# FFN weight rounding moved from VectorE's tail steps to quarter and half steps of GpSimd and ScalarE inside the scan loop

**Profiler page.** The page is one execution under the profiler, slowest core; times in us unless marked ns, Lnnn a source line. Parts: engine busy times, 40 slices in busy tenths (PEclk is TensorE's granted clock), DMA queues, the critical chain, the costliest instruction groups (busy, mean ns, idle before and its releaser), DMA issues.

```text
span 111.7 us, 1729 instructions; the slowest of 8 cores (110.0 to 111.7 us)
## 1 busy us (share of the span) xinstructions
PE 84.1 (75%) x537; PEld 50.9 (46%) x537; DVE 95.4 (85%) x155; ACT 65.4 (59%) x199; POOL 73.7 (66%) x100
## 2 busy tenths in 40 slices
PE   5979968685896499875388784974795997795960
PEld 4746845251752265421123252650782555345760
DVE  5379999999999799999999999985889979779700
ACT  4269748929978356873852633724438685345471
POOL 3504438999999856869987684399934570734751
PEclk9999999999679958999955799999999999999998
DMA  3992220000111100000000000000000000000011
GB/s 94 224 245 92 51 54 0 0 6 9 41 35 26 35 3 6 0 0 0 0 0 0 0 6 0 0 0 0 3 0 0 0 0 3 6 0 0 0 47 47
DMA packets 3081, 2.89 MB, mean 26 GB/s; under 512 B 512, under 2 KB 2688, under 8 KB 3072
## 3 DMA queue, kind: packets, MB, share of 16 engines
q1 hardware_dynamic: 3072, 2.78, 9.7%
HBM read 1.73 MB, written 0.26 MB: 18 GB/s over the span
## 4 chain that ended last, share of the span: by engine, by line
DVE 41%; POOL 20%; issue 14%; PE 12%; ACT 6%; SPq 3%; DMA 2%; POOLq 1%; DVEq 0%
DVE hh L830 12%; PE bank L1047 10%; DVE bank L822 9%; POOL pp L357 6%; SPq L297 3%; POOL rstd L367 2%; DVE bank L930 2%; POOL wn L414 2%; POOL hn L385 2%; POOL ve L365 2%; DMA du<-part 2%; DVE xsc L926 2%; DVE ham L949 1%; DVE hv L945 1%; POOL part L328 1%
## 5 line engine op out<-in xcount | busy, mean ns | idle before, releaser
L357 POOL TENSOR_TENSOR pp<-hh,crep 128x512 f32<-128x512 f32 x31 | 39.1, 1272 | 11.1 <-DVE hh L830 10.0
L830 DVE TENSOR_TENSOR_SCAN hh<-av,bank 128x512 f32<-128x512 f32 x32 | 38.5, 1207 | 0.0
L483 ACT ACTIVATE av<-bank,asc 128x255 f32<-128x255 f32 x64 | 26.5, 471 | 16.9 <-PE bank L1047 16.8
L1047 PE MATMUL bank<-du,sel 128*128 128x256 bf16 x104 | 20.4, 311 | 10.0 <-DVE hh L830 8.1
L822 DVE TENSOR_TENSOR bank<-bank,brep 128x512 f32<-128x512 f32 x32 | 21.6, 677 | 0.9 <-PE bank L1047 0.7
L1047 PEld LDWEIGHTS bank<-du,sel 128*128 128x128 bf16 x104 | 8.6, 107 | 23.6 <-DVE hh L830 13.7
L1047 PE MATMUL bank<-idle 128*128 128x512 bf16 (+1 forms) x57 | 14.4, 389 | 1.2 <-DVE idle L753 1.2
L1047 PE MATMUL bank<-pp,first 128*32 128x256 f32 x128 | 11.5, 439 | 1.5 <-DVE pp L839 1.5
L1047 PEld LDWEIGHTS bank<-idle 128*128 128x128 bf16 x57 | 6.2, 111 | 5.0 <-DVE idle L753 1.2
L1047 PE MATMUL bank<-x2T,wmix 128*128 128x128 f32 (+1 forms) x36 | 6.4, 321 | 2.1 <-ACT x2T L602 2.1
L1047 PE MATMUL bank<-part,selp 128*128 128x256 bf16 x48 | 5.7, 273 | 1.6 <-DVE hh L830 1.2
(11 more groups left out here) (165 smaller groups left out, 168.3 us busy)
## 6 DMA issues: line engine op xcount, KB each, us to landing
du<-part SPq DMA_DIRECT2D x24, 32.0 KB, 1.9
mat<-in_mats SPq DMA_DIRECT2D x1, 640.0 KB, 8.3
wq<-in_wq SPq DMA_DIRECT2D x1, 560.0 KB, 6.9
first<-in_first SPq DMA_DIRECT2D x1, 269.0 KB, 2.7
out_rows<-yo SPq DMA_DIRECT2D x4, 64.0 KB, 1.6
first<-in_first SPq DMA_DIRECT2D x1, 222.0 KB, 3.0
```

The costliest lines, as they stand in the source:

```text
L357: nc.gpsimd.tensor_tensor(seqs(pp[i % NH][:, :]), seqs(hh[i % NH][:, :]), slots(crep, i), ALU.mult).then_inc(read_g, 1)
L483: ins = nc.scalar.activation(a[:, k, 1:SEQ], dt[:, k, 1:SEQ], ACT.Exp, scale=asc[:, g:g + 1])
L830: nc.vector.tensor_tensor_scan(hh[i % NH][:, :], av[i % NB][:, :], bank[U_BANK[i % NU_BANK]][:, :], 0.0, ALU.mult, ALU.add).then_inc(state ...
L1047: return nc.tensor.matmul(o, lhsT, rhs, start=start, stop=stop, **kw)
```

**Old kernel.**

- time of the kernel: 112.97 us, median of 3 (112.74 to 113.24)
- profiled execution: 113.54 us, span of its slowest core 111.7 us, other cores 110.0 to 111.2
- loop, 9 to 68 us: VectorE idle 0.7 us before an instruction, GpSimd idle 10.0 us until a scan ended, 4.5 us until ScalarE had parts ready
- tail, 72 to 79 us, busy: VectorE 4.95, ScalarE 3.35, GpSimd 6.45, TensorE 4.12 us of 7.00
- 79 to 82.4 us, busy: VectorE 3.30, ScalarE 0.42, GpSimd 2.98, TensorE 3.33 us of 3.40
- 82.4 to 88 us, busy: VectorE 5.13, ScalarE 4.50, GpSimd 2.36, TensorE 4.21 us of 5.60
- wide weight steps on VectorE: L846 at 72.88 (0.77 us), L850 at 74.70 (0.73 us), L853 at 75.77 (1.31 us)
- the same forms elsewhere: `ve` 128x2 on GpSimd at 54.58: 0.20 us; `xsc` 128x8 on VectorE at 89.17: 0.17 us; quotient L930 128x128 at 89.61: 0.30 us
- weight steps on GpSimd: L398 128x768 1.81 us, L400 128x768 1.50 us at 80.56; L398 128x352 0.93 us, L400 128x352 0.79 us
- rsqrt steps on GpSimd in the tail: first `ve` starts at 73.01 and takes 0.68 us; last `rstd` of unit 0 ends at 77.92
- chain that ended last, shares: VectorE 41%, GpSimd 20%, TensorE 12%, ScalarE 6%

**Computes.**

```python
def fp4_quant_dequant(x):            # blocks of 16 along the last dim
    xb = x.reshape(shape[:-1] + (shape[-1] // BLOCK, BLOCK))
    scale = jnp.maximum(jnp.max(jnp.abs(xb), axis=-1, keepdims=True) / 6.0, 1e-12)
    xn = xb / scale
    idx = jnp.searchsorted(_MID, jnp.abs(xn))
    return (_GRID[idx] * jnp.sign(xn) * scale).reshape(shape)   # grid 0 0.5 1 1.5 2 3 4 6

x = _layernorm(x + ssm(x))           # h = exp(A dt) h + dt x b;  y = h c + D x
x = _layernorm(x + fourier(x))
x = _layernorm(x + time_mix(x))
gate, up = q(x) @ q(w_gate).T, q(x) @ q(w_up).T
x = _layernorm(x + q(silu(gate) * up) @ q(w_down).T)
```

**Patch.** The three wide VectorE steps are gone. The rounding now takes the form that the kernel already uses for x and h: a bf16 grid made of the square of the quotient plus a base, added to the quotient and then subtracted from. ScalarE makes the grid of the weights in two halves of 560 columns, by a Square at items 7 and 8 and an Identity with a bias at items 13 and 15. GpSimd adds it in quarters of 280 columns after items 14, 16, 17 and 18, and subtracts after items 19, 24, 26 and 28. Both pieces of `back_on_scales` keep only the multiplication by the scales, and both now stand right after the loop, ahead of `numerator(0)`. The scales of the weights and the factors of the weight copies take the rounding form's constants. The order of the other instructions is kept.

```diff
 LN_EPS = 1e-5
 K_CLAMP, K_EPS = 60.0, 1e-8
-EXP_MASK = 0x7F800000
 X_STEPS = 7
-HALF_DOWN = 1.0 - 2.0 ** -24
-MAGIC = 1.5 * 2.0 ** 22
 SQ_SCALE = (2.0 ** 22 / 6.0) ** 0.5
...
 TIE_DOWN = 1.0 + 2.0 ** -22
 VEC_QUOTIENTS = (3,)
+W_HALF, W_QUARTER = WQN // 2, WQN // 4
+W_GRIDS = {7: 0, 8: 1, 13: 2, 15: 3}
+W_SUMS = {14: 0, 16: 1, 17: 2, 18: 3}
+W_DIFFS = {19: 0, 24: 1, 26: 2, 28: 3}
...
         wdT = sb("wdT", [P, len(FCH), P])
         wn = sb("wn", [P, WQN])
-        wp = sb("wp", [P, WQN])
+        wgrid = sb("wgrid", [P, WQN], BF16)
+        base = sb("base", [P, 1])
         wam = sb("wam", [P, WQN // QB])
...
         def _(pool):
             nc.gpsimd.memset(nhalf[:, :], -0.5).then_inc(g_prep, 1)
+            nc.gpsimd.memset(base[:, :], SQ_BASE).then_inc(base_ok, 1)
             nc.gpsimd.memset(zeros[:, :], 0.0).then_inc(g_prep, 1)
...
                                         ALU.mult).then_inc(h_s[t], 1)
+            def weights_on_grid(q):
+
+                c = slice(q * W_QUARTER, (q + 1) * W_QUARTER)
+                pool.wait_ge(w_grid, 3 + q // 2)
+                nc.gpsimd.tensor_tensor(wn[:, c], wn[:, c], wgrid[:, c], ALU.add).then_inc(w_pool, 1)
+
+            def weights_rounded(q):
+
+                c = slice(q * W_QUARTER, (q + 1) * W_QUARTER)
+                pool.wait_ge(w_pool, 2 + q)
+                nc.gpsimd.tensor_tensor(wn[:, c], wgrid[:, c], wn[:, c], ALU.subtract).then_inc(w_pool, 1)
+
             def back_on_scales(begin, end):
                 c, b = slice(begin, end), slice(begin // QB, end // QB)
-                pool.wait_ge(w_steps, 6)
-                nc.gpsimd.tensor_tensor(wn[:, c], wn[:, c], wp[:, c], ALU.subtract).then_inc(w_pool, 1)
-                pool.wait_ge(w_pool, 4 if begin else 2)
+                pool.wait_ge(w_pool, 9)
                 nc.gpsimd.tensor_tensor(blocks(wq[:, c]), blocks(wn[:, c]), spread(wsc[:, b]), ALU.mult).then_inc(w_pool, 1)
...
                 if i == 9:
                     lowest(1)
+                if i in W_SUMS:
+                    weights_on_grid(W_SUMS[i])
+                if i in W_DIFFS:
+                    weights_rounded(W_DIFFS[i])
                 if i == N0 + 4:
...
                     rsqrt(1, 0, sq2, rs2)
+            back_on_scales(0, WGU)
+            back_on_scales(WGU, WQN)
             numerator(0)
...
             rsqrt(2, 0, sq3, rs3)
             rsqrt(1, 2, sq2, rs2)
-            back_on_scales(0, WGU)
             numerator(1)
...
             rsqrt(2, 1, sq3, rs3)
             rsqrt(2, 2, sq3, rs3)
-            back_on_scales(WGU, WQN)
             normalise_h(0)
...
                                               scale=cst[:, C_1MK + i:C_1MK + i + 1]), f'mix {2 * i + 1}')
+            def weights_grid(step_no):
+
+                h = step_no % 2
+                c = slice(h * W_HALF, (h + 1) * W_HALF)
+                if step_no < 2:
+                    act.wait_ge(w_pool, 1)
+                    nc.scalar.activation(wgrid[:, c], wn[:, c], ACT.Square, scale=SQ_SCALE).then_inc(w_grid, 1)
+                else:
+                    act.wait_ge(w_grid, 1 + h)
+                    act.wait_ge(base_ok, 1)
+                    nc.scalar.activation(wgrid[:, c], wgrid[:, c], ACT.Identity, bias=base[:, :]).then_inc(w_grid, 1)
+
             def gate_up_weights():
...
                 for o, b, name, n in ((wgT, UP_BANK[0], 'wgT', 5), (wuT, G_BANK[0], 'wuT', 6)):
                     act.wait_ge(p_prep, n)
-                    step(nc.scalar.activation(o[:, :], bank[b][:, 0:FF], ACT.Copy, scale=-1.0 / TIE_DOWN), name)
+                    step(nc.scalar.activation(o[:, :], bank[b][:, 0:FF], ACT.Copy, scale=TIE_DOWN ** -2), name)
...
                 for j, (_, n) in enumerate(FCH):
                     step(nc.scalar.activation(wdT[0:n, j, :], bank[A_BANK[1]][0:n, j * P:(j + 1) * P], ACT.Copy,
-                                              scale=-1.0 / TIE_DOWN), f'wdT {j}')
+                                              scale=TIE_DOWN ** -2), f'wdT {j}')
...
                     nc.scalar.preload_act_table_set("exp_and_others")
                 prep(i)
+                if i in W_GRIDS:
+                    weights_grid(W_GRIDS[i])
                 if i == N0 + 4:
...
                                         apply_absolute_value=True).then_inc(w_steps, 1)
                 dve.wait_ge(w_steps, 1)
-                nc.vector.tensor_scalar(wsc[:, :], wam[:, :], 1.0 / 6.0, 1e-12, ALU.mult, ALU.max).then_inc(w_steps, 1)
+                nc.vector.tensor_scalar(wsc[:, :], wam[:, :], TIE_DOWN / 6.0, TIE_DOWN * 1e-12, ALU.mult, ALU.max).then_inc(w_steps, 1)
                 dve.wait_ge(w_steps, 2)
...
                 nc.vector.tensor_tensor(seqs(pp[i % NH][:, :]), seqs(hh[i % NH][:, :]), slots(crep, i),
                                         ALU.mult).then_inc(read_v, 1)
-
-            def rounded_weights(step):
-
-                if step == 0:
-                    dve.wait_ge(w_pool, 1)
-                    nc.vector.tensor_single_scalar(wp[:, :].bitcast(I32), wn[:, :].bitcast(I32), EXP_MASK,
-                                                   ALU.bitwise_and).then_inc(w_steps, 1)
-                if step == 1:
-                    dve.wait_ge(w_steps, 4)
-                    nc.vector.tensor_scalar(wp[:, :], wp[:, :], 1.0, MAGIC, ALU.max, ALU.mult).then_inc(w_steps, 1)
-                if step == 2:
-                    dve.wait_ge(w_steps, 5)
-                    nc.vector.scalar_tensor_tensor(wn[:, :], wn[:, :], HALF_DOWN, wp[:, :], ALU.mult,
-                                                   ALU.add).then_inc(w_steps, 1)
-
...
             key_value_scan(0)
             inverse(0)
-            rounded_weights(0)
             time_mix(0)
             fourier_rows(1)
-            rounded_weights(1)
             fourier_rows(2)
-            rounded_weights(2)
             quantise_x(0, 0, 4)
...
             def gate_up_transposes():
-                pe.wait_ge(w_pool, 3)
+                pe.wait_ge(w_pool, 10)
                 pe.wait_ge(x3_ok, TILES_TO[0])
...
             def down_transposes():
-                pe.wait_ge(w_pool, 5)
+                pe.wait_ge(w_pool, 11)
                 pe.wait_ge(x3_ok, TILES_TO[1])
```

More of the change, by code:

```diff
@@ L8 @@
 BF16 = mybir.dt.bfloat16
-I32 = mybir.dt.int32
 ALU = mybir.AluOpType
@@ L210, in build @@
         sel_v = sem("selectors_vector"); selp_v = sem("selectors_by_part"); bc_g = sem("bc_weights_repeated"); sel_g = sem("selectors_gpsimd"); w_steps = sem("weight_quant_vector"); w_pool = sem("weight_quant_gpsimd")
+        w_grid = sem("weight_grid"); base_ok = sem("grid_base")
         z_mm = sem("dt_product"); b_mm = sem("b_product"); c_mm = sem("c_product")
```

**Estimate beforehand.** VectorE was taken to bound the loop, and a chain of short steps through VectorE, GpSimd and ScalarE the part after it. 3.65 - 1.1 - 0.4 = about 2.2 us less gave 110.8 us, range 109.2 to 112.4.

**Outcome.** Change in run time: -1.1%.

The kernel after takes 111.83 us, median of 4 runs (111.42 to 112.12), beside 113.1 us before in the same comparison: ratio 0.989, 95% interval 0.9858 to 0.9922, 1.27 us less. A second comparison on another chip gave 0.9912 (0.9875 to 0.9949). 110.8 us had been forecast, within 109.2 to 112.4. In some executions a few cores run longer at a lower granted clock; the medians of the times include these executions and the ratios leave them out, so a ratio can differ a little from the quotient of the medians.

The account below looks back on a forecast made before the run.

Parts of the forecast that it names:

- What removing the rounding brings in the tail: Tail up to the clamp of unit 1: rsqrt about 1.45 us earlier, xsc and quotient 2.2 us less, 3.65 us together.
- What the loop costs: Loop: eight GpSimd steps, 5.9 us together, mostly fit idle time, lag up to about 2 us; ScalarE's four fit its waits.
- The rival: Loop steps delay reads and scans, multiplications delay wkv: 1.5 us more than the tail returns, 114.4 us; slower by over 0.5%: 0.06.
- What the multiplications cost: After the loop: 1.50 and 0.79 us fill GpSimd's 2.67 us idle before wkv; 0.4 us charged for denominator sum and lag.
- What TensorE gives back later: Tail: about 1.1 us lost again, as unit 2's products, weight transposes and idle multiplications come only 2.5 us earlier.

**Why the direction was right and the size too large.**

**The main cause.** The kernel got faster because the rounding of the FFN weights left the tail, and it got only 1.27 us faster (113.1 to 111.83 us, ratio 0.989, interval 0.9858 to 0.9922) because the multiplications by the scales, moved to the place right after the loop, hold up VectorE there. With those two multiplications alone put back to where they had been, and all the rest of the change kept, the kernel took 110.62 us beside 114.11 us before, ratio 0.9678 (0.9626 to 0.973). So the rest of the change holds a gain of about 3%, and the move of 2.29 us of GpSimd work into idle time gave two thirds of it back by these ratios, and 1.5 of 2.7 us in the tail by the means of the cores. It is the place that costs: in the kernel before, stripped of the rounding and with nothing added to the loop, the same two multiplications held the same VectorE steps when they stood right after the loop (6.05 to 7.30 us for the stretch that takes 4.58 otherwise), and did not at their old place.

The tail is read in stretches below. It begins with VectorE's clamp of unit 0 (sequence 0); then come VectorE's read of item 31, the last of the loop, and its key scan; the gated numerator is GpSimd's step behind them, followed by unit 0's rsqrt steps on GpSimd; then VectorE's `xam`, `xsc` and quotient quantise unit 0's FFN input, and the clamp of unit 1 opens the work on sequence 1.

**What removing the rounding brings in the tail: right.** Forecast was 3.65 us up to the clamp of unit 1. Measured, on every core: from the gated numerator to unit 0's last rsqrt 4.87 to 3.62 us, and from `xam` to the clamp of unit 1 3.66 to 1.38 us, together 3.5 us. Most of it is not the own time of the steps taken away, but time for which they held others. GpSimd's small `ve` step beside VectorE's weight step had taken 1.03 us and takes 0.19; VectorE's `xsc` beside GpSimd's subtraction had taken 1.45 us and takes 0.18; the quotient went from 1.51 to 0.43 us. Leaving only the rounding out of the kernel before made the tail 2.73 us shorter, with 0.9 us still lost where the multiplication held `xsc`.

**What the loop costs: right.** Nothing that lasts had been forecast for the eight steps of 280 columns on GpSimd and the four on ScalarE. The clamp that follows the last scan started at 67.59 us in the mean of the eight cores before and at 67.28 us after. GpSimd's eight steps took 0.71 to 0.74 us each, as forecast; in the items with the new steps its reads fell at most 1.2 to 1.4 us behind the scans, at item 21 (0.57 before), where 2 had been forecast. With the multiplications back in place, the kernel with the loop steps was not slower than the one that has neither rounding nor loop steps (ratios 0.9678 and 0.9751, tails 38.57 us both). And on cores whose clock stays up until 50 us the loop's scans take 55.98 or 55.99 us from first to last with the added steps and without them. The rival, that late reads or ScalarE's steps delay the scans, is not borne out.

**What the multiplications cost: the step that failed.** The forecast put them into the 2.67 us that GpSimd had idled and charged 0.4 us for VectorE's sum for the denominator and the lag. That sum, `wk`, hardly changed: 0.42 us before, 0.41 on core 0 and 0.62 on core 1. It had read in the tail that such a GpSimd step stretches `xsc` and the quotient, but did not lay the same reading over all the VectorE steps in the new place: the read of item 31, which VectorE itself does, and the key scan. Those two were held instead: the stretch from the clamp of unit 0 to the gated numerator grew from 4.58 us to 6.03 to 7.31 us, by core, that is by 1.45 to 2.7 us. Without the multiplications it is 4.58 us on all cores.

It has two forms. On five cores the read of item 31 takes 2.01 us and the scan 1.27; on three the read takes its usual 0.68 us and the scan 1.98. The trace puts the starts of GpSimd's multiplication and VectorE's read within 0.04 us of each other in both; that one or the other is served first is inferred from the lengths. The first form also leaves TensorE without work for 2.3 to 2.8 us, where it had idled 1.1 to 1.5 us. On three of those five cores (0, 4 and 6) the granted clock was 0.67 to 0.74 in the 4 us from 68 us on, part of it at 1.2 GHz, the four products of the gate (2.08 us on core 0, 1.13 on core 1) ran long, and the stretch was 7.3 us; on the two others (3 and 7) it was 0.90 and 0.91 there and 0.68 and 0.66 in the next 4 us, the stretch was 6.4 us, and the rsqrt stretch behind it 3.9 and 4.0 us. That the low clock comes with the held read, and makes the difference between 6.4 and 7.3 us, is seen over three traces, two of the kernel after and one with the multiplications in the same place and nothing in the loop: of 19 cores with a held read 14 ran at half clock somewhere between 68 and 76 us, and the other five, at full clock, took 6.42 to 6.44 us and had a usual rsqrt stretch. No core without a held read, in any trace, ran at half clock there. What decides between the 14 and the five is open. Since the time is that of the slowest core, the worst form counts.

That the length of a hold goes with the instruction that causes it was shown by cutting the multiplications into eight: of the read and the scans there none took over 0.91 us. But the eight pieces took 4.49 to 4.62 us instead of 2.29, about 0.8 us more because eight instructions take longer than two even unhindered and some 1.4 us more because they waited for VectorE in turn, and the stretch was still 6.24 to 6.38 us.

**What TensorE gives back later: too large.** Forecast were 1.1 us lost again because products, weight transposes and idle multiplications would come only 2.5 us earlier. Measured: from the clamp of unit 1 to unit 1's `xam` 6.59 us before, 6.85 us after, a loss of 0.26 us. TensorE had idled 1.29 us before, until unit 1's time mix was ready for its product; in the kernel after that product follows 0.28 us behind its input. The idle time took up most of what TensorE's fixed work would have cost. In the kernel with the multiplications put back, where the two stretches ahead of the clamp of unit 1 are 2.65 us shorter and not 3.5, the loss is at most 0.02 us.

**The sum.** Forecast: 3.65 - 1.1 - 0.4 = 2.2 us. Measured in the tail: 3.5 - 0.26 - (1.45 to 2.7), and the whole tail was 41.30 us before and 39.42 to 40.73 us after, 0.6 to 1.9 us less; 0.3 us came from the earlier end of the loop in the means of the cores, half of it from a first scan that starts earlier, which no run ties to the change. Two terms were wrong by more than half a microsecond each, with opposite signs: that the time lay in the range owes something to luck.

**What stays open.** The kernel with the multiplications put back is 3.5 us faster than before (110.62 beside 114.11 us) and the one without rounding and without loop steps 2.7 us (111.42), though both tails are 2.7 us shorter. Most of the difference is which core is slowest: the mean span of the cores over all executions is 111.1 us before, 108.1 and 108.2 us in these two. Since the tail of each of these kernels is alike on all cores to 0.04 us, what is left lies ahead of the tail: first scans start between 9.6 and 10.8 us, and the loops differ. Over all eight traces first to last scan takes 55.98 or 55.99 us on 23 of the 24 cores whose granted clock stays up until 50 us, and 56.0 to 58.4 us on those where TensorE runs at half clock somewhere between 28 and 44 us. Which cores get that, and whether the added steps make it more or less frequent, no run shows.

**What to carry to other kernels.**

Idle time of GpSimd is free only beside VectorE steps that it does not hold up. Before moving a GpSimd step that reads SBUF, list VectorE's steps in the new place and mark those with two SBUF inputs (here `tensor_tensor`, scans and `scalar_tensor_tensor`) and `tensor_scalar` from SBUF to SBUF; each may be held for the whole GpSimd step, or hold it. The loop here took eight such steps for nothing: VectorE's products and scans there have an input in PSUM, and beside GpSimd's reads and the new steps they kept their 0.67 to 0.70 and 1.19 to 1.22 us. Where GpSimd work has to stand beside two-input steps, look for a place where they are off the chain or few. Of the places tried here the old one was the best, since only `xsc` is held there, for 1.0 us. Cutting the work into pieces mostly shifts the wait to the other engine and adds a fixed part for each instruction.

**What was not expected of the hardware.**

One run of one program showed two patterns of holds on its cores (read 2.01 and scan 1.27 us, or 0.68 and 1.98 us) where the trace has the two engines start within 0.04 us of each other, and these differ by 0.4 us at the gated numerator even where the clock stays up (6.03 and, on three cores of a second trace, 6.42 to 6.44 us). A hold of VectorE also reached TensorE's clock: granted 1.00 over 68 to 72 us on core 1, 0.73 on core 0, where TensorE had idled 2.46 us. The Trainium skill, "TensorE: Matmul & The Clock Gate", section "Part 1: The HAM clock gate", says that by default the engine is throttled and that activity releases the throttle; by that rule idle time on TensorE is what lowers the clock, and the trace agrees as far as the half clock begins at about 69.8 us, inside the idle 2.46 us. On cores 3 and 7, with the same hold, the clock was 0.90 and 0.91 there and fell to 0.68 and 0.66 only in the next 4 us, so much the same idle time brought the low clock at different places of the chain, and on three of the seven cores with a held read in the second trace of the same kernel it brought none.
